# Attention and expert layer: where LN1 and the clears stand, how the gates are transposed, and how the second bias is multiplied

### What is the reference?

```python
x = x + attention(layernorm(x), ctx, ctx, W_Q, W_K, W_V, W_O)   # layernorm here is LN1
# attention: softmax(q k^T / 4, axis=heads), times v, times W_O
z = layernorm(x)
logits = z @ Wr + br
gates = softmax(logits of the 2 largest, 0 elsewhere)            # [token, 8]
h = relu(z @ W1[e] + b1[e])
out = sum_e gates[e] * (h[e] @ W2[e])
out = out + gates @ b2                                           # the second bias
x = x + out
```

### What does the change do?

Three things are changed. LN1 of batches 5 to 7 is computed before period 2, `v_pad` is cleared by GpSimd, and the clear of the second half of `q_stack` stands earlier. The gates are stored 32 wide (8 used, the rest cleared once) and transposed by VectorE in 32x32 blocks, in place of two TensorE transposes and a copy by ScalarE. The second bias then multiplies, for each tile of tokens, four blocks of 32 tokens, each in its own row and column group of TensorE; `b2` is loaded four times, once for each group of rows.

```diff
-        b2_sb = sb("b2_sb", [E, D])
+        b2_sb = sb("b2_sb", [P, D])
...
-        gates = sb("gates", [P, 2, TT, E])
-        gatesT = sb("gatesT", [E, S])
+        gates = sb("gates", [P, 2, TT, 32])
+        gatesT = sb("gatesT", [P, TT, 32])
...
             def attend_values(b):
...
-                wait(pe, gatesT_taken, b)
...
-            def transpose_gates(b):
-                pe.wait_ge(gates_made, b + 1)
-                pe.wait_ge(v_taken, min(b + 4, B))
-                for t in range(TT):
-                    mm = nc.tensor.transpose(misc_ps[0:E, t * P:(t + 1) * P], gates[:, b % 2, t, :], ident[:])
-                mm.then_inc(gatesT_done, 1)
-
             def gated_b2(b):
-                pe.wait_ge(gatesT_taken, b + 1)
+                pe.wait_ge(gatesT_made, b + 1)
...
                 for t in range(TT):
-                    mm = nc.tensor.matmul(misc_ps[:, t * P:(t + 1) * P], gatesT[:, t * P:(t + 1) * P], b2_sb[:],
-                                          start=True, stop=True)
+                    for g in range(P // 32):
+                        rows = slice(32 * g, 32 * g + E)
+                        mm = nc.tensor.matmul(misc_ps[32 * g:32 * g + 32, t * P:(t + 1) * P], gatesT[rows, t, :],
+                                              b2_sb[rows, :], start=True, stop=True)
...
-            def take_gatesT(b):
-                wait(act, b2_done, b)
-                take(gatesT[:], misc_ps[0:E, 0:S], gatesT_done, b, gatesT_taken)
...
-            act.dma_start(b2_sb[:], b2).then_inc(small_in, 16)
+            for g in range(P // 32):
+                act.dma_start(b2_sb[32 * g:32 * g + E, :], b2).then_inc(small_in, 16)
...
+            def transpose_gates(b):
+                dve.wait_ge(gates_made, b + 1)
+                wait(dve, b2_done, b)
+                nc.vector.transpose(gatesT[:].rearrange("p t e -> p (t e)"),
+                                    gates[:, b % 2].rearrange("p t e -> p (t e)")).then_inc(gatesT_made, 1)
...
# VectorE, period
                     make_gates(g)
+                    transpose_gates(g)
...
-                if i == 2:
-                    ln1(5 * TT, NT, 4)
...
# VectorE, before the periods
             k_lo(1)
-            nc.vector.memset(v_pad[:], 0.0).then_inc(v_zeroed, 1)
-            q_lo(1)
             dve.wait_ge(x_in, 16)
             ln1(2 * TT, 3 * TT, 2)
             ln1(3 * TT, 5 * TT, 3)
-            dve.wait_ge(small_in, 64)
+            q_lo(1)
+            ln1(5 * TT, NT, 4)
+            dve.wait_ge(small_in, 112)
...
# GpSimd, period
-                if i == 2:
-                    ln1_rest(5 * TT, NT, 4)
...
# GpSimd, before the periods
+            nc.gpsimd.memset(gates[:], 0.0).then_inc(gates_zeroed, 1)
             pool.wait_ge(neg_half_made, 2)
+            nc.gpsimd.memset(q_stack[:, 1].bitcast(F32), 0.0).then_inc(q_zeroed[1], 1)
             ln1_rstd_of(0, TT, 0)
+            nc.gpsimd.memset(v_pad[:], 0.0).then_inc(v_zeroed, 1)
             ln1_rstd_of(TT, 2 * TT, 1)
-            nc.gpsimd.memset(q_stack[:, 1].bitcast(F32), 0.0).then_inc(q_zeroed[1], 1)
...
             ln1_rest(3 * TT, 5 * TT, 3)
+            ln1_rest(5 * TT, NT, 4)
```

More of the change, by code:

```diff
@@ L150, in build @@
             sem("gates_made"))
-        gatesT_done, gatesT_taken, b2_done, b2_added = (
-            sem("gatesT_done"), sem("gatesT_taken"), sem("b2_done"), sem("b2_added"))
+        gates_zeroed, gatesT_made, b2_done, b2_added = (
+            sem("gates_zeroed"), sem("gatesT_made"), sem("b2_done"), sem("b2_added"))
         h_done, relu_made, y_done, gated = sem("h_done"), sem("relu_made"), sem("y_done"), sem("gated")
@@ L426, in period @@
                     expert_down(g, 1)
-                    transpose_gates(g)
                 if there(now):
@@ L461, in _ @@
             pe.wait_ge(neg_ident_made, 1)
-            pe.wait_ge(small_in, 64)
+            pe.wait_ge(small_in, 112)
             for i in range(2, PERIODS):
@@ L585, in period @@
                     relu(g, 2)
-                    take_gatesT(g)
                 if there(now):
@@ L627, in _ @@
             take_q_hi(1)
-            act.wait_ge(small_in, 64)
+            act.wait_ge(small_in, 112)
             for i in range(2, PERIODS):
@@ L735, in make_gates @@
                 dve.wait_ge(router_step, at + 4)
-                nc.vector.tensor_tensor(gates[:, b % 2], gated_onehot[:, 0], gated_onehot[:, 1], ALU.add).then_inc(gates_made, 1)
+                nc.vector.tensor_tensor(gates[:, b % 2, :, 0:E], gated_onehot[:, 0], gated_onehot[:, 1],
+                                        ALU.add).then_inc(gates_made, 1)
+            def transpose_gates(b):
[3 more added lines that the diff above has]
+                                    gates[:, b % 2].rearrange("p t e -> p (t e)")).then_inc(gatesT_made, 1)
             def add_expert(b, e):
@@ L836, in _ @@
             dve.wait_ge(pool_made, 1)
+            dve.wait_ge(gates_zeroed, 1)
             for i in range(2, PERIODS):
```

### What does the profiler show before the change?

One profiled execution on the slowest core, in us unless ns is written; L12 is line 12 of the kernel. 1 busy time (PEld: TensorE's weight loads), 2 busy tenths in 40 slices (PEclk: granted clock), 3 DMA queues, 4 the chain that ended last, 5 costly groups with the idle time before them and its releaser, 6 DMA issues.

```text
span 226.5 us, 4618 instructions
## 1 busy us (share of the span) xinstructions
PE 197.2 (87%) x1568; PEld 172.0 (76%) x1568; DVE 170.0 (75%) x438; ACT 135.6 (60%) x325; POOL 120.8 (53%) x141
## 2 busy tenths in 40 slices
PE   1546562769998999999999999999999999999994
PEld 0216340538977997999799979997999799789994
DVE  4378492888896879888988898889798888636443
ACT  2213732574884777677767776767666766644641
POOL 1044729999588728661866186618672965010000
PEclk9999975595899999999999999999999999999999
DMA  6797994516130505050506050605000000000000
GB/s 191 206 233 218 261 320 150 160 31 177 55 95 14 171 3 162 0 170 25 161 4 183 11 157 9 175 21 148 0 3 23 3 0 1 26 1 3 23 0 26
DMA packets 22007, 20.51 MB, mean 91 GB/s; under 512 B 1880, under 2 KB 20320, under 8 KB 21984
## 3 DMA queue, kind: packets, MB, share of 16 engines
q1 hardware_dynamic: 19280, 18.75, 29.1%
q10 hardware_dynamic: 2704, 1.46, 2.3%
HBM read 12.87 MB, written 7.34 MB: 89 GB/s over the span
## 4 chain that ended last, share of the span: by engine, by line
PE 77%; POOL 10%; DVE 4%; DMA 3%; issue 2%; ACT 2%; SPq 0%; DVEq 0%; ACTq 0%; POOLq 0%
PE y_ps L384 26%; PE h_ps L372 20%; PE score_ps L316 6%; PE misc_ps L328 6%; PE score_ps L306 5%; POOL quarter_sum L862 3%; POOL half_sum L860 3%; PE misc_ps L287 2%; PE misc_ps L354 2%; PE misc_ps L277 2%; DMA k_stack<-k_scratch 2%; PE score_ps L372 2%; DMA x_all<-in_x 2%; PE misc_ps L336 1%; DVE ln_stats L636 1%
## 5 line engine op out<-in xcount | busy, mean ns | idle before, releaser
L542 ACT ACTIVATE hT<-h_ps,b_sb 128x256 f32<-128x256 f32 x118 | 49.4, 470 | 37.5 <-PE h_ps L372 37.5
L384 PE MATMUL y_ps<-w_sb,hT 128*128 128x128 f32 x512 | 68.5, 277 | 0.0
L384 PEld LDWEIGHTS y_ps<-w_sb,hT 128*128 128x128 f32 x512 | 63.5, 191 | 2.9 <-issue 0.4
L860 POOL TENSOR_TENSOR half_sum<-e_sb 128x512 f32<-128x512 f32 x32 | 40.9, 1278 | 36.5 <-ACT e_sb L516 36.5
L698 DVE TENSOR_TENSOR attn<-e_sb,e_rcp 128x1024 f32<-128x1024 f32 x32 | 48.1, 1504 | 9.8 <-ACT e_rcp L523 9.8
L690 DVE TENSOR_REDUCE shift_m<-score_ps 128x128 fp32r<-128x1024 f32 x32 | 38.8, 1214 | 1.6 <-PE score_ps L306 1.5
L862 POOL TENSOR_TENSOR quarter_sum<-half_sum 128x256 f32<-128x256 f32 x32 | 38.1, 1191 | 2.5
L372 PE MATMUL h_ps<-x1T_hi,w_lo 128*128 128x256 f32 x118 | 38.3, 325 | 1.1 <-issue 0.8
L516 ACT ACTIVATE e_sb<-score_ps 128x1024 f32<-128x1024 f32 x32 | 32.7, 1023 | 7.8 <-PE score_ps L316 7.8
L751 DVE SCALAR_TENSOR_TENSOR acc<-y_ps,gates,acc 128x128 f32<-128x128 f32 x96 | 29.0, 343 | 8.5 <-PE y_ps L384 7.1
L372 PE MATMUL h_ps<-x1T_lo,w_hi 128*128 128x256 f32 x118 | 33.6, 284 | 0.0
(11 more groups left out here) (90 smaller groups left out, 255.4 us busy)
## 6 DMA issues: line engine op xcount, KB each, us to landing
k_scratch<-k_parts SPq DMA_DIRECT2D x16, 256.0 KB, 2.6
k_stack<-k_scratch SPq DMA_DIRECT2D x16, 256.0 KB, 3.8
q_stack<-q_scratch SPq DMA_DIRECT2D x32, 128.0 KB, 2.8
q_scratch<-q_parts SPq DMA_DIRECT2D x8, 256.0 KB, 2.1
w_sb<-in_w SPq DMA_DIRECT2D x1, 1024.0 KB, 8.4
out_y<-y_out SPq DMA_DIRECT2D x8, 128.0 KB, 1.8
x_all<-in_x ACTq DMA_DIRECT2D x1, 768.0 KB, 5.8
ctxT<-in_ctx_t SPq DMA_DIRECT2D x1, 640.0 KB, 5.8
```

Source lines behind the costliest of these rows:

```text
L384: mm = nc.tensor.matmul(y_ps[:, j % 2, t * D:(t + 1) * D], hT[:, j % 2, c, t * P:(t + 1) * P], w2_sb[:, e * HC + c, :], start=(c == 0), st ...
L542: op = nc.scalar.activation(hT[:, j % 2, c, :], hidden(j)[:, c * S:(c + 1) * S], ACT.Relu, bias=b1_sb[:, e * HC + c:e * HC + c + 1])
L860: nc.gpsimd.tensor_tensor(half_sum[:], e[:, 0:HQ // 2], e[:, HQ // 2:HQ], ALU.add).then_inc(sum_step, 1)
```

### What were the times without the change?

| | before |
|---|---|
| median of runs | 229.7 us |
| the profiled execution's own time | 228.25 us |
| its span in the trace | 226.5 us |
| PE (TensorE) busy | 197.2 us, 87% |
| DVE (VectorE) busy | 170.0 us, 75% |
| ACT (ScalarE) busy | 135.6 us, 60% |
| POOL (GpSimd) busy | 120.8 us, 53% |

### Did it help?

Faster: a run takes 3.1% less time than it did.

The changed kernel takes 222.41 us (median of 4 runs, 221.81 to 223.39) where the kernel before takes 229.67 us (228.50 to 230.72). The ratio is 0.969, with a 95% interval of 0.963 to 0.975. The profiled execution's own time is 222.06 us, its span 220.3 us, which is 6.2 us less than the 226.5 us before.

The account below looks back on a forecast made before the run. The prediction took TensorE to bound the kernel from about 62 us on, with waits mostly through GpSimd and VectorE before 52 us; -4.6 + 0.3 - 0.4 = -4.7 us gave 225.0 us, range 222.4 to 228.0 us.

Parts of the forecast that it names:

- the main cause: Third stretch: with LN1 finished ahead, GpSimd starts unit 2's head sum 5.4 us earlier, 5.0 at the projection: -4.6 us.
- the start: Before the first scores: three added bias loads delay ScalarE's first k copy, scores move to about 19.5 us: +0.3 us.
- the steady part: Gapless TensorE stretch: transposes go, 0.2 us a batch; 16 narrow bias instructions add 0.3; with ScalarE's saved copy, -0.4 us overall.
- a slack of 1.3 us: At the start: VectorE, busy with LN1, takes the first scores' maximum only at 20.48 us, 1.3 us after they could be taken.
- a credit for ScalarE's copy of the gates: Steady part: ScalarE's saved copy of 0.37 us counts where ScalarE is late, turning +0.1 us a batch into -0.4 us overall.
- The feared case: Second bias, strongest way to a slower kernel: 16 instructions at 160 ns each add 1.9 us a batch, ending near 240 us.

### Why the forecast of 225.0 us had the direction and the main cause, and was too cautious by 2.6 us

The main cause is the wait of GpSimd for an LN1 step that nobody needed yet. Before, GpSimd idled 3.94 us until VectorE had the variances of batches 5 to 7, then spent 1.33 us on their power, and the head sum of the third unit stood behind both. With that LN1 work alone put back into the changed kernel, its span, from the first instruction to the last, grew from 220.3 to 225.2 us. The forecast had counted 4.6 us for it and the run shows 4.9 us; the cause and the size of this term held. (It took the idle time to begin near 29.9 us; by its row, 33.63 less 3.94, it began at 29.69 us.) The clock is not the cause: the mean granted clock rose from 0.954 to 0.977, but with LN1 alone moved, executions at 0.955 had spans of 225.2 and 225.4 us and those at 0.977 had 224.8 to 226.3 us.

The forecast missed in two other terms, the start and the steady part, and their errors have opposite signs: it had the start at a cost of 0.3 us and the gates part at a gain of 0.4 us, where the first head sum came 0.8 us late and the spans show a gain of 2.1 us. The measured 222.41 us lies at the very low end of the range that it gave, 222.4 to 228.0 us.

The term for the start was too small, and its cause is only half of what happened. The forecast said that three more load issues on ScalarE, 0.5 us each, would delay the first scores to about 19.5 us, and that this would cost 0.3 us. The scores came at 19.47 us. The issues took 1.59 us in place of 0.58 us, so 0.34 us each, and ScalarE's first copy of k came at 7.15 us in place of 6.10 us. But another delay was longer and hid this one in the changed kernel: GpSimd now clears `v_pad` (1.80 us) exactly while VectorE normalises the first batch, and the two normalising instructions took 1.87 us in place of 0.60 us. With `b2` loaded once, as before, and the clear still there, the low part of k was at 7.99 us against 8.02 us; with clear and loads both moved, it came at 6.64 us and the scores at 18.22 us. The loads come close all the same: with only the LN1 work put back their issues took 2.23 us, and there the low part of k, at 8.03 us, had to wait 0.18 us for ScalarE. A kernel with the clear moved and the loads left was not run, so what each costs alone is not shown. The Trainium skill, "SBUF — State Buffer", section "Who interferes with whom", says that VectorE in a two-port mode, which an operation like this normalisation can enter, and GpSimd contend for one pair of ports, that the first to issue holds it for its whole instruction, and that the other waits. By that rule VectorE would wait for the end of the clear, and the rows agree: the clear was first (6.15 against 6.23 us), and the two instructions ended 0.15 us after it (8.10 against 7.95 us).

The cost of that delay was 0.82 us at the first head sum. The forecast had read a slack of 1.3 us on VectorE's path alone, which took the first maximum only at 20.48 us, and had added that the LN1 work moved ahead would just fill the time; so it expected the maximum 0.3 us later. It was 0.32 us later, but not by that sum. In the changed kernel VectorE was done with LN1 and stood idle for 0.51 us until the scores were there, 1.33 us after they had begun, so that before the slack had been 20.48 - 18.14 - 1.33 = 1.01 us, and 1.33 us of delay less 1.01 us is the 0.32 us. The LN1 work added nothing: with it put back into its old place the first maximum was at 20.82 us, against 20.80 us. And the slack that counted was not VectorE's. TensorE has an order of its own there: 2.05 us of scores and 0.85 us of a projection precede the first subtraction, so before it had only 21.74 - 18.14 - 2.90 = 0.70 us of slack, and the subtraction itself took 0.94 us in place of 0.74 us in the chain: 1.33 - 0.70 + 0.20 = 0.83 us.

The term for the steady part failed most. The forecast took 58 ns for each of the 16 narrow instructions of the bias, from the attention product, so 0.93 us in place of 0.64 us, took off 0.2 us for the transposes, and made the gates part worth 0.4 us in all. The 16 took 0.57 us, 36 ns each, less than the 0.64 us of the 4 wide ones. With the transposes gone, TensorE's period fell from 22.54 to 22.26 us, 0.28 us a batch; with the whole gates part undone it was 22.54 us again and the span 2.1 us longer. The mistake was to carry the rate of instructions with 256 columns streamed over to ones with 128. The starts in the trace show it. The 16 narrow instructions of the bias start in groups of four, the four within 0.03 us of each other and the groups 0.11 to 0.13 us apart; the 32 of the attention product, with all 128 rows and 256 columns streamed, also start in fours, but 0.20 to 0.24 us apart. Full-width instructions of the experts' second product, with 128 columns, start 0.11 us apart one by one. (None of the three is split into high and low parts, as the experts' first product is.) So four narrow ones take the time of one wide one of the same length. The columns streamed account for the whole difference, and nothing is left for the 8 rows in place of 128. The Trainium skill, "TensorE: Matmul & The Clock Gate", section "Why this matters for your kernels", says that small products on distinct row and column groups run concurrently. By that rule the four narrow instructions of a group would run side by side, and the trace agrees: the four start within 0.03 us.

The other half of that term, a credit for ScalarE's copy of the gates, has no row. At +0.1 us a batch TensorE alone would have made +0.8 us in 8 batches, so the -0.4 us holds a credit of 1.2 us. No run shows it: from 66 to 190 us the chain of waits of the kernel before has no instruction of ScalarE.

The feared case, 160 ns for each of the 16 and 15 us more, did not come. 160 ns was the mean of the 4 wide instructions with 8 rows (0.64 us), and it is not their rate: two of them start 0.11 to 0.12 us behind the one before, and the rest of the 0.64 us is 0.21 us from the first start to the second and 0.19 us from the last start to the next product.

The fall of 6.2 us in span is thus LN1 -4.9 us, clears +0.8 us, gates and bias -2.1 us. The +0.8 us is what is left of the sum: 226.5 us before, less 2.1 us for the gates, would be 224.4 us, and the kernel with all but LN1 had 225.2 us. It is smaller than the spread of one kernel's executions, but events inside those two traces have it too: the first attention product came 0.94 us later in the kernel with all but LN1 than in the kernel before (44.72 against 43.78 us). The clears alone were not run. The parts also do not simply add. LN1 ahead with everything else as before moved the first maximum from 20.48 to 22.84 us and gained only 1.3 us of the span; counted in that order the same 6.2 us is LN1 -1.3 us, clears and the place of the low part of q -2.8 us (225.2 to 222.4 us), gates and bias -2.1 us. The clears cost a little by themselves and pay because they make room for LN1.

The medians fell by 7.3 us (5.7 to 8.5 us by the interval of the ratio), which contains the 6.2 us. The difference of 1.1 us lies in which executions were traced: that of the kernel before took 228.25 us, 1.42 us under the median of 229.67 us, and that of the changed kernel 222.06 us, 0.35 us under its median. The kernel before varied from 227.6 to 230.3 us in 15 executions on another chip; why it does is open.

### What carries over to other kernels?

Work that is needed late, but stands in an in-order engine's program between two urgent steps, costs its whole wait; moved ahead, it gains only as much as the engine that makes its input has room, so look for what must make way (here a clear of 1.76 us on VectorE and a wait for ScalarE's copy of q). Before a clear goes to GpSimd, look at which VectorE instruction runs beside it. Slack is to be read on every in-order engine that passes the result on, not on the first one. The time of an instruction is to be taken from ones of the same type that stream as many columns.

### What did the runs show of the hardware?

- Two VectorE instructions of normalisation (128x128, SBUF to SBUF) took 0.60 us alone and 1.86 to 1.87 us beside a GpSimd clear of 128x2048, in all traces where the two met, the kernel before included (12.30 us, beside the clear of `q_stack`).
- GpSimd's sum of 128x256 took 0.73 us with VectorE idle or at a maximum out of PSUM, and 1.59 to 1.60 us beside VectorE's product of two SBUF operands. Where the product started first, it was the sum of 128x512 that took 2.34 us in place of 1.29 us (changed kernel, 46.56 us).
- Narrow TensorE instructions (32 columns of the array) started in fours within 0.03 us: a group of four took 0.11 to 0.13 us with 128 columns streamed and about 0.22 us with 256.
- VectorE's transpose of a 128x64 tile in blocks took 0.24 us; TensorE's two transposes of the gates and ScalarE's copy of them took 0.22 us in the chain and 0.37 us.
- The granted clock was at half twice in every trace between 30 and 60 us. The first stretch was 31.4 to 45.0 us before and 37.0 to 40.4 us in the changed kernel, and as short as 3.3 us in others (33.9 to 37.2 us with LN1 alone moved); the second was 51.9 to 58.7 us before and 47.3 to 54.1 us in the changed kernel. Starting everything 1.24 us earlier left 0.8 us of it at the end.
